# Context from sums of keys times rows, side jobs spread by TensorE time, all of h's gate parts made in the first pass

**Trace summary.** The page is one execution under the profiler, slowest core; times in us unless marked ns, Lnnn a source line. Parts: engine busy times, 40 slices in busy tenths (PEclk is TensorE's granted clock), DMA queues, the critical chain, the costliest instruction groups (busy, mean ns, idle before and its releaser), DMA issues.

```text
span 1425.7 us, 28192 instructions
## 1 busy us (share of the span) xinstructions
PE 1224.7 (86%) x7237; PEld 1011.4 (71%) x7237; DVE 650.1 (46%) x1479; ACT 567.1 (40%) x1490; POOL 848.4 (60%) x870
## 2 busy tenths in 40 slices
PE   2466779888889999558898999899999998999977
PEld 1344557666677777357898999899988876666755
DVE  5874323332535433424454555555533335453432
ACT  6222334333522333233444445555555553224312
POOL 4677777777767765677777777777776711100100
PEclk9986899999999999879999999999999999999979
DMA  6465576666769996567777878788843300100100
GB/s 185 135 208 185 196 228 222 213 220 225 231 200 366 303 289 226 177 217 234 248 243 229 253 247 266 246 259 260 259 145 93 105 13 19 37 28 10 38 19 17
DMA packets 120356, 259.98 MB, mean 182 GB/s; under 512 B 22402, under 2 KB 46856, under 8 KB 120200
## 3 DMA queue, kind: packets, MB, share of 16 engines
q1 hardware_dynamic: 81256, 153.84, 34.9%
q0 software_dynamic: 37632, 103.01, 21.7%
q10 hardware_dynamic: 1312, 1.31, 0.3%
HBM read 196.36 MB, written 61.74 MB: 181 GB/s over the span
## 4 chain that ended last, share of the span: by engine, by line
PE 51%; POOL 18%; issue 15%; DMA 6%; DVE 4%; ACT 3%; ACTq 2%; POOLq 2%; DVEq 0%; SPq 0%
PE low_banks L1207 13%; PE bank L1002 12%; POOL XROW L686 12%; PE low_banks L1236 6%; POOL rows_by_source L674 6%; PE low_banks L1002 6%; DMA XROW<-xn_rows,source_rows 4%; PE low_banks L1245 3%; PE bank L1097 3%; ACT rings L889 2%; PE bank L1160 2%; DMA rows_by_source<-rings,places_by_source 2%; POOLq L660 1%; ACTq L409 1%; DVE AGG_in L1389 1%
## 5 line engine op out<-in xcount | busy, mean ns | idle before, releaser
L674 POOL DMA_INDIRECT rows_by_source<-rings,places_by_source x392 | 404.7, 1032 | 157.1 <-issue 115.5
L686 POOL DMA_INDIRECT XROW<-xn_rows,source_rows x392 | 395.7, 1010 | 138.7 <-issue 106.5
L1207 PE MATMUL low_banks<-XROW,rings 128*128 x984 | 277.7, 431 | 67.5 <-ACT rings L850 35.6
L889 ACT ACTIVATE rings<-XROW,small 128x256 f32 x492 | 209.7, 496 | 257.0 <-POOLq L690 185.2
L1236 PE MATMUL low_banks<-rings 128*128 128x128 f32 x1968 | 245.9, 279 | 48.8 <-ACT rings L889 48.7
L1236 PEld LDWEIGHTS low_banks<-rings 128*128 128x128 f32 x1968 | 235.7, 195 | 58.0 <-issue 53.2
L848 ACT ACTIVATE rings<-low_banks x123 | 125.6, 1021 | 362.3 <-PE low_banks L1207 265.2
L1207 PEld LDWEIGHTS low_banks<-XROW,rings 128*128 128x128 f32 x984 | 198.2, 212 | 99.7 <-issue 71.7
L1245 PE MATMUL low_banks<-rings 128*128 128x128 f32 x1968 | 237.0, 277 | 0.0
L1245 PEld LDWEIGHTS low_banks<-rings 128*128 128x128 f32 x1968 | 229.5, 194 | 0.2 <-issue 0.2
L1487 DVE SCALAR_TENSOR_TENSOR rings<-rings,target_no 128x512 f32<-128x512 f32 x123 | 91.3, 744 | 130.6 <-PE low_banks L1207 125.2
(11 more groups left out here) (326 smaller groups left out, 1374.0 us busy)
## 6 DMA issues: line engine op xcount, KB each, us to landing
rings<-rows_by_source SPq DMA_DIRECT2D x123, 514.0 KB
rings<-edges_by_target SPq DMA_DIRECT2D x123, 512.0 KB, 5.2
rows_by_source<-rings,places_by_source POOLq DMA_INDIRECT x392, 4.4
XROW<-xn_rows,source_rows POOLq DMA_INDIRECT x392
xn_rows<-XROW SPq DMA_DIRECT2D x5, 640.0 KB, 8.9
x_plus_mix_rows<-AGG_in SPq DMA_DIRECT2D x5, 640.0 KB, 8.6
x_again<-x_plus_mix_rows SPq DMA_DIRECT2D x5, 640.0 KB, 4.4
AGG_in<-in_x SPq DMA_DIRECT2D x4, 640.0 KB, 8.1
```

The source lines that it names most:

```text
L674: gp.indirect_dma_start(row_dram[:, :], On(ap=ADDR[:, k:k + 1], axis=0), GST[q % 4][:, j, :], None).then_inc(s_sc[q % 4], 16)
L686: gp.indirect_dma_start(GATH[q % 4][:, j, :], None, xn_dram[:, :], On(ap=SRCI[:, k:k + 1], axis=0)).then_inc(s_ga[q % 4], 16)
L889: last = act.activation(GW_ROWS[i % 2][:, j, :], GATHF[:, ds(at, C)], ACT.Copy, scale=RELW[:, i % 4, j:j + 1])
L1207: last = mm(low[:, ds((slot + (j * C + 1)).with_bounds(min_val=j * C + 1, max_val=1025 + j * C), C - 1)], OHT[i % 2][:, j * P:(j + 1) * P] ...
```

**Starting point.**

| what | us |
| --- | --- |
| median of 3 runs (lowest to highest) | 1425.77 (1417.02 to 1426.31) |
| the profiled execution's own time | 1427.47 |
| its span in the profile | 1425.7 |
| TensorE matmul busy | 1224.7 (86%) |
| VectorE busy | 650.1 (46%) |
| ScalarE busy | 567.1 (40%) |
| GpSimd busy | 848.4 (60%) |
| last product of a first-pass entry ends | 601.3 |
| first product of the second pass starts | 620.5 |
| last product of the second pass ends, about | 1160 |

**Task.**

```python
xn = layernorm(x)                                # rows
# graph part
h = (xn - mean_col(xn)) * rsqrt(var_col(xn) + EPS) * gamma + beta
a_in  = segment_sum((h @ W_in + b_in)[src] * iw, dst)
a_out = segment_sum((h @ W_out + b_out)[dst] * ow, src)
xi = concat(a_in, a_out) @ W_x2i + b_x2i
hh = h @ W_h2h                                   # h's part of both gates
input_gate = sigmoid(xi[:, :256] + hh[:, :256])
new_gate   = tanh(xi[:, 256:] + hh[:, 256:])
h = new_gate + input_gate * (h - new_gate)
# mix part, 8 heads of 32
q, k, v = split(xn @ Wqkv)
k = softmax(k, axis=nodes)
context = einsum('nhd,nhv->hdv', k, v)           # per head
gate = sigmoid(gelu((layernorm(xn) * ln_g + ln_b) @ Wg1 + bg1) @ Wg2 + bg2)
out = (einsum('nhd,hdv->nhv', q, context) * gate) @ Wproj + bproj
x = x + h + out
x = x + ffn(layernorm(x))                        # shared MLP and top 2 of 4 experts
```

**Change tried.**

- The context is no longer the sum over blocks of keys times values. A new stage forms the sums of keys times rows of xn (13 steps, two blocks each), and two small products with the value weights make the context of it. The values are not computed, and the tile that held them is gone.
- All 8 products of h's part of the gates are made per group in the first pass. The half for the input gate is copied to a tile, stored to DRAM, and loaded back in the second pass, where VectorE adds it to the gate parts; those parts no longer contain h's product.
- The side jobs start at entry 4. How many an entry takes is set by a weight for each kind of job; the last 14 jobs run behind the first pass. The lists by source are among the jobs. The clears of both sum tiles stand behind the jobs.
- The variance of the normed rows comes from sums that exist already; the mix gate's products come ahead of the keys, with weights loaded by a group of their own.

```diff
-FIRST_LOADS, FIRST_BEFORE = 20, 4
+GATE_LOADS, FIRST_LOADS, FIRST_AT = 6, 14, 4
 X_BY_ACT = 2
 GATE_ORDER = (2, 0, 3, 1)
 PART_BANKS = 6
-FIRST_AT, X_AT, MIDDLE_AT = 3, (83, 84, 85, 86, 87), 88
-MIXED_AT, STORE_AT = (98, 102, 106, 110, 114), (91, 94, 97, 100, 103)
-RANK_PER_ENTRY, LISTS_AT, DENSE_FROM, DENSE_TO, DENSE_JOBS = 2, (2, 5, 8, 11), 14, 119, 178
+RANK_PER_ENTRY, DENSE_FROM, DENSE_TO = 2, 4, 122
+SUM_STEPS = -(-NB // 2)
+
+SECTIONS = ((("rows", 12 * NG, 0.55), ("lists", 4, 0.6), ("keys", 3 * NG, 1.45), ("values", 1, 0.5), ("peak", 2, 0.3),
+             ("shift", NG + 2, 1.0), ("sums", SUM_STEPS, 1.7), ("turned", 1, 0.7), ("context", KC, 0.5),
+             ("weights", 1, 0.9), ("query", 4 * NG, 1.08))
+            + sum(((("mix%d" % g, 3, 1.45), ("new%d" % g, 4, 1.08), ("gate%d" % g, 4, 1.08)) for g in range(NG)), ())
+            + (("scaled", 2, 1.75), ("combined", 4, 2.15)))
+BEHIND = 14
...
-    def jobs_until(i):
-        return DENSE_JOBS * min(max(i - DENSE_FROM, 0), DENSE_TO - DENSE_FROM) // (DENSE_TO - DENSE_FROM)
-
-    return [(RANK_PER_ENTRY if i * RANK_PER_ENTRY < NB + 2 else 0,
-             1 if i in LISTS_AT else jobs_until(i + 1) - jobs_until(i))
-            for i in range(ENT)]
+
+    jobs = [(name, weight) for name, n, weight in SECTIONS for _ in range(n)]
+    inside = len(jobs) - BEHIND
+    per_entry = sum(w for _, w in jobs[:inside]) / (DENSE_TO - DENSE_FROM)
+    plan, done, at, due = [], {}, 0, 0.0
+    for i in range(ENT):
+        first = at
+        if i >= DENSE_FROM:
+            due += per_entry
+        while at < inside and (due >= jobs[at][1] / 2 or i == ENT - 1):
+            due -= jobs[at][1]
+            done[jobs[at][0]] = i
+            at += 1
+        plan.append((RANK_PER_ENTRY if i * RANK_PER_ENTRY < NB + 2 else 0, at - first))
+    return plan, done
+
+
+PLAN, DONE_AT = entry_plan()
+X_FROM, STORE_FROM = DONE_AT["context"] + 5, DONE_AT["peak"] + 5
+X_AT, MIDDLE_AT = tuple(X_FROM + c for c in range(NG)), X_FROM + NG
+STORE_AT = tuple(STORE_FROM + 3 * c for c in range(NG))
+MIXED_AT = tuple(DONE_AT["mix%d" % g] + 6 for g in range(NG))
+GATE_AT = tuple(DONE_AT.get("gate%d" % g, ENT) + 6 for g in range(NG))
 
```

The side jobs of TensorE:

```diff
+                def gate():
+                    taken(hg_done)
+                    for q in range(4):
+                        m, h = divmod(q, 2)
+                        gate_done = product(HN, [(Wg2s[0:GH, m * P:(m + 1) * P], HG[0:GH, h * HN:(h + 1) * HN])])
+                        yield
+
                 for g in range(NG):
-                    rows_done, norm_done, hg_done = [], [], []
+                    norm_done = []
                     for which in range(3):
-                        rows_done.append(transposes(lambda j, g=g: XROW[:, g * GB + j, :], which))
...
                         norm_done.append(transposes(lambda j: XNNR[:, j, :], which))
                         yield
+                    if g:
+                        yield from gate()
                     taken(norm_done)
+                    hg_done = []
                     for h in range(2):
...
-                    taken(rows_done)
-                    for first_col in (C, 2 * C):
-                        for q in range(3):
-                            b, ps = job()
-                            for j in range(2 * q, min(2 * q + 2, GB)):
-                                n = (g * GB + j) * P
-                                for k in range(KC):
-                                    last = mm(ps[:, (j % 2) * C:(j % 2 + 1) * C], XH[:, k, n:n + P],
-                                              Wq[:, k, first_col:first_col + C], start=k == 0, stop=k == KC - 1)
-                            last.then_inc(full[b], 1)
-                            yield
-                    taken(hg_done)
-                    for q in range(4):
-                        m, h = divmod(q, 2)
-                        product(HN, [(Wg2s[0:GH, m * P:(m + 1) * P], HG[0:GH, h * HN:(h + 1) * HN])])
-                        yield
-                v_done = [(b, free[b].n) for b in range(4, 8)]
+                yield from gate()
+                yield from lists(1)
+                pe.wait_ge(s_w1, 16 * FIRST_LOADS)
+                for g in range(NG):
+                    taken(rows_done[g])
+                    for q in range(3):
+                        b, ps = job()
+                        for j in range(2 * q, min(2 * q + 2, GB)):
+                            n = (g * GB + j) * P
+                            for k in range(KC):
+                                last = mm(ps[:, (j % 2) * C:(j % 2 + 1) * C], XH[:, k, n:n + P],
+                                          Wq[:, k, C:2 * C], start=k == 0, stop=k == KC - 1)
+                        last.then_inc(full[b], 1)
+                        yield
+                product(C, [(first_p[:, :], Wq[:, 0, 2 * C:3 * C])])
+                yield
                 pe.wait_ge(s_kmax, 1)
                 b, ps = job()
...
-                pe.wait_ge(s_kexp, NG)
+                pe.wait_ge(s_ones, 1)
+                halves = [job() for _ in range(KC)]
+                for s in range(SUM_STEPS):
+                    rows = range(2 * s, min(2 * s + 2, NB))
+                    pe.wait_ge(s_kexp, rows[-1] // GB + 1)
+                    for n in rows:
+                        for k, (b, ps) in enumerate(halves):
+                            last = mm(ps[:, 0:C], XROW[:, n, k * P:(k + 1) * P], KROW[:, n, :], start=n == 0, stop=n == NB - 1)
+                            if n == NB - 1:
+                                last.then_inc(full[b], 1)
+                    yield
+                sums_done = [(b, free[b].n) for b, _ in halves]
...
+                taken(sums_done)
+                pe.wait_ge(s_wv, 1)
                 for m in range(KC):
-                    product(P + 1, [(KROW[:, b, m * P:(m + 1) * P], VROW[:, b, m, :]) for b in range(NB)])
+                    product(P + 1, [(GT_KX[:, k, m * P:(m + 1) * P], WV[:, k, m, :]) for k in range(KC)])
                     yield
...
                     pe.wait_ge(s_h, g + 1)
-                    for q in range(4):
-                        m, h = divmod(q + 4, 2)
+                    for q in range(8):
+                        m, h = divmod((q + 4) % 8, 2)
                         n = slice(lo + h * HN, lo + (h + 1) * HN)
                         product(HN, [(Wh[:, k, m * P:(m + 1) * P], XH[:, k, n]) for k in range(KC)])
                         yield
...
-                for _ in range(9):
-                    yield
-
-
-            more_lists, turn = lists(1), dense()
+
+
...
             for i, (_, njobs) in enumerate(PLAN):
                 v = entry(pe, 0, i)
@@ -1209,11 +1266,12 @@
                               start=False, stop=True, skip_group_check=True)
                 last.then_inc(s_mm, 1)
                 for _ in range(njobs):
-                    next(turn if i >= DENSE_FROM else more_lists, None)
+                    next(turn)
                 if 1 <= i < ENT - 1:
                     pe.wait_ge(s_ev, i)
                     restart((1024 - slot).with_bounds(min_val=0, max_val=1024))
-            assert next(turn, "done") == "done" and next(more_lists, "done") == "done"
+            for _ in turn:
+                pass
...
-                pairs = [(WC[1][:, k, m * P:(m + 1) * P], AOUT[:, k, seg]) for k in range(KC)]
-                if m < 2:
-                    pairs += [(Wh[:, k, m * P:(m + 1) * P], XH[:, k, seg]) for k in range(KC)]
-                product(HN, pairs)
+                product(HN, [(WC[1][:, k, m * P:(m + 1) * P], AOUT[:, k, seg]) for k in range(KC)])
```

ScalarE, VectorE and the queue of transfers:

```diff
                         copy_out(OG[:, m, g * GN + h * HN:g * GN + (h + 1) * HN], b, ps[:, 0:HN])
                         yield
+                    if g:
+                        act.wait_ge(s_hps, 16 * g)
+                    for q in range(4):
+                        m, h = divmod(q, 2)
+                        b, ps = next_bank()
+                        copy_out(HPART[:, m, h * HN:(h + 1) * HN], b, ps[:, 0:HN])
+                        if q == 3:
+                            act.wait_ge(free[b], full[b].n)
+                            act.sem_inc(s_hp, 1)
+                        yield
...
-                dve.wait_ge(s_wc, 1)
-                for c in range(5):
-                    v.memset(F1[:, c * GB * C:(c + 1) * GB * C], 0.0)
-                    yield
-                for c in range(NG - 1):
-                    clear_mixed(c)
-                    yield
-
...
-                    next(turn if i >= DENSE_FROM else more_lists, None)
-            assert all(next(t, "done") == "done" for t in (rank, more_lists, turn))
-
-            clear_mixed(NG - 1)
+                    next(turn)
+            assert next(rank, "done") == "done"
+            for _ in turn:
+                pass
+            for c in range(NG):
+                clear_mixed(c)
+            dve.wait_ge(s_wc, 1)
+            v.memset(F1[:, :], 0.0)
...
```

(131 more changed lines are left out.)

94 lines of the change are left out of this document (45 added, 49 removed).

**Forecast.** The prediction took GpSimd's scatters with waits behind crowded TensorE to limit the first pass, and its gathers to be the second's floor. Terms 25 + 15 - 2 = 38 us gave 1388 us, range 1368 to 1411.

**Outcome.** The kernel now needs 3.0% less time.

| what | before | after |
| --- | --- | --- |
| median of 4 runs (lowest to highest), us | 1425.6 (1417.02 to 1426.31) | 1380.7 (1379.16 to 1382.75) |
| ratio, 95% interval | | 0.9699, 0.966 to 0.9739 |
| span of the profiled execution, us | 1425.7 | 1377.4 |
| last scatter issued (GpSimd), at us | 607.67 | 579.30 |
| last gather issued (GpSimd), at us | 1142.14 | 1117.49 |

The change is faster by 44.9 us. Four differences of the table give the 48.3 us between the two spans: 28.4 us in the first pass; -3.7 us in the second pass's gathers (534.5 us from last scatter to last gather before, 538.2 after); 12.6 us because TensorE follows the last gather by 11.7 instead of 24.3 us; and 11.0 us in the last stage, whose code the diff leaves alone. Before, the second pass's last product ends at 1166.6 us, as the last stage starts, and not at about 1160 us.

A forecast was written before the change was run, and what follows sets the result against it.

The forecast's parts named there:

- three terms: Whole kernel: 25 us from first-pass waits, 15 us from the second pass, less 2 us at the change of passes.
- the 25 us: First pass: spreading jobs by TensorE time removes 25 of GpSimd's 39.1 us of waits for ScalarE's staging.
- The stretch quoted: First pass, 450 to 500 us: TensorE busy 49.95 of 50 us; the waits fall mostly where side jobs crowd it.
- TensorE's sum in that pass hardly moves: First pass: context work 11 us less, h's gate parts add 21 to 23 us, about 21 us of jobs go behind.
- The fourteen jobs behind the pass: Behind the first pass: about 21 us of jobs go where TensorE is busy 28.39 of 50 us; about 9 us leave.
- 15 us forecast from a shorter trail: Second pass: TensorE loses 12.4 + 8.7 us of h's products near its end; 15 of 21 us counted as gain.
- The reason given: Second pass: GpSimd waits only 4.9 us for ScalarE, so its gathers set a floor; the rest is TensorE trailing less.
- 2 us forecast as loss: Change of passes: jobs and clears delay the second pass's first product, but gathers run meanwhile; 2 us taken off.
- The way to the other side: Slower case, 1442 us: waits stay, 21 us of jobs plus clears lie bare; slower by over 1% given 0.06.

**Why the prediction was right in its sum, and where it missed.**

The prediction gave 1388 us, 38 us less than before: 25 us from shorter waits in the first pass, 15 us from TensorE following the last gather more closely, less 2 us at the change of passes. Measured: 1380.7 us, 44.9 us less.

The main cause is shown: the side jobs crowded TensorE in the second half of the first pass (busy 99.91 of 100 us from 430 to 530 us), ScalarE's staging came late, and GpSimd, whose scatters bound the pass, stood waiting 39.1 us. Spread by TensorE time and from entry 4 on, the waits are 12.2 us and the last scatter is issued 28.4 us earlier. With the jobs alone spread by number again, from entry 14 to 119, the waits were 35.2 us, the last scatter came 21.4 us later and the last stage 16.1 us later, and the kernel took 1402.1 us for 1380.7. All else that the change did to the pass, its clears put behind it among them, so took no more than 3.9 us off the waits. How much lies with the weights and how much with the earlier start is not parted.

The sum came out partly by luck: its three terms missed by +3.4, -2.4 and -1.7 us, which nearly cancel, and the 25 us stood there without a working. Marks of two traces with the same code up to the mark lie up to 2.9 us apart, so misses of this size cannot be read closely.

- **First pass, 25 of the 39.1 us of waits forecast to go.** 26.9 us went, and the last scatter is 28.4 us earlier, of which 21.4 belong to the spreading. The rest may be the smaller context work: with 10.9 us of key products added, the last scatter came 5.5 us later, so an estimate for taking about as much out is 5 us; about 2 us are not assigned. The place was read too narrowly. The stretch quoted, 450 to 500 us, held 3.1 us of the waits; 7.3 us lay from 380 to 450 us, where two of the three pieces (3.31 and 3.65 us) follow the old context's product, which ran as two jobs of 6.20 and 5.74 us, and 21.3 us lay from 500 to 610 us.
- **TensorE's sum in that pass hardly moves.** Right. Keys and values cost 47.8 us and the old context product 11.9; keys and the new sums cost 24.5 and 24.8, so 10.4 us left, less the small products. That h's gate parts could move in is shown: with their input half back in the second pass, which takes 16 products or about 17 us out of the first, the last scatter was at 579.0 us for 579.3.
- **The fourteen jobs behind the pass.** They were counted as work that leaves the pass and so helps it. With none behind, the last scatter came 9.1 us later, 6.5 us of it a scatter held by the clear, and the gathers took 10.6 us less, so the last stage started 1.0 us earlier: in that trace they bring nothing and do no harm. It is the shortest of four executions (1380.6 to 1399.0 us, median 1389.6), so this is shown for no more than that one.
- **Second pass, 15 us forecast from a shorter trail.** 12.6 us: TensorE starts the last stage 11.7 us after the last gather was issued, before 24.3. With the input gate's half of h's products back in the second pass the trail was 23.9 us, and the last stage started 8.9 us later. The reason given holds: GpSimd waited only 4.9 us for ScalarE in the last 105 us of that pass, so its issue is a floor, and 21 us less TensorE work can win only the trail.
- **Change of passes, 2 us forecast as loss.** The gathers took 3.7 us more than before, from the last scatter to the last gather. The clear of the out sums' tile, made in one piece, lengthened one gather from 0.95 to 7.28 us. In 5 pieces no gather was held, and still the last gather came only 1.5 us earlier, so the hold explains at most that. With no job left behind the first pass the gathers took 527.6 us for 538.2, so what stands at the change of passes does lengthen them. How the 3.7 us come about is not traced, and they are little more than the spread.
- **The last stage: the step that was missing.** The sum had no term for it, and in the profiled executions it took 248.2 us against 259.2, with the same code. Its 997 or 998 matmuls ran at a mean granted clock of 0.95 after and 0.91 before (there more of the time at 1.2 GHz, the lower of the two levels), and length times clock is 235.8 and 235.9 us, so the clock is the whole difference. Through five other variants the stage took 250.6 to 259.4 us, wherever it began, and 260.2 with 8.6 us of work added. Without these 11.0 us the traces give 37.2 us, close to the forecast 38. What decides the clock there stays open, and so does how much of the gain is lasting: beside the variant with only the clear cut up (1380.9 us), the kernel before took 1416.5 us, 35.6 more.

The Trainium skill's page "TensorE: Matmul & The Clock Gate", section "HAM oscillation — how this bites in real kernels", says that a kernel whose matmul bursts are parted by long waits for transfers falls back to the low clock again and again. The traces agree in part. In the last stage of the kernel before, the stretch where TensorE was busy least, 32.22 of 40 us, had a clock of 0.79; but it also fell to 0.91 in a stretch with 38.64 of 40 us busy, and after the change it stood at 0.99 in one with 33.80.

The way to the other side that was named was that the waits stay, and that the 21 us of jobs and the clears at the change of passes lie bare. It did not come true: the waits fell to 12.2 us. The first product of the second pass came 20.8 us after the last scatter was issued, before 12.8, but the gathers went on meanwhile, and TensorE, which is not busy throughout the pass (41.86 of 50 us from 650 to 700), caught up.

**What to carry to other kernels.**

When filler work is laid between the steps of a pipeline, spread it by the time it takes on the engine that is nearly full, not by its number, and over the whole pipeline: counted by number and started ten steps later, the same work brought the last scatter 21.4 us and the last stage 16.1 us later. Look for an engine that waits in a few long pieces while another is at 50 of 50 us in one stretch and at 31 in another; that wait is what spreading can win, and the issue time of the waiting engine is the floor under it. And before a gain is assigned, compare the stages that the change leaves alone: here one of them moved by 11 us through its clock. Take two traces of the same code before a step of 3 us in a mark is read.

**What the runs showed of the hardware that was not expected.**

- A clear of 128 x 6400 on VectorE (5.39 us) held an indirect transfer that GpSimd was issuing: 7.28 us, 7.44 us for a scatter, where 0.95 is usual. In all six kernels with the clear in one piece the transfer beside it took 5.56 to 7.44 us and ended 1.36 or 1.37 us after the clear, whether it had begun before the clear or after it. In 5 pieces of 1.12 us the transfers beside them took 0.94 to 1.53 us. The Trainium skill's page "SBUF — State Buffer", section "Who interferes with whom", says that on this chip a VectorE instruction with at most one input in SBUF, outside its 2-port modes, does not contend with GpSimd. A clear has no input, and here it held GpSimd. In which mode it ran no trace shows: if in none of those modes, the measurement goes against the sentence, and the measurement decides.
- One stage with unchanged code took 248.2 to 259.4 us in seven kernels' traces, at mean granted clocks of 0.95 to 0.91; length times clock was 235.3 to 236.1 us in all seven.
